# A second-layer bias as a two-row float32r product, and a PSUM copy moved from VectorE to ScalarE

## The diff under test

The bias b2 is split into a high part, whose low 12 bits are zero, and the rest; both stand as two float32r rows, and the weights are a 2 x 128 block of float32r ones. The copy of the turned attributes is taken from VectorE's list and put into ScalarE's, one quad further on than the gate beside it.

```diff
+def stack_halves(dve, link, K, out, x, high, low):
+    link.run(dve.tensor_scalar(high.bitcast(I32)[:, :], x.bitcast(I32)[:, :], -4096, None, ALU.bitwise_and))
+    link.run(dve.tensor_tensor(low[:, :], x[:, :], high[:, :], ALU.subtract))
+    link.run(dve.tensor_scalar(high[:, :], high[:, :], K.col3[0:2, 0:1], None, ALU.mult))
+    link.run(dve.scalar_tensor_tensor(out[:, :], low[:, :], K.col3[0:2, 1:2], high[:, :], ALU.mult, ALU.add))
...
-        b2_3 = sb("b2_3", [3, F], BF16)
+        b2_part = sb("b2_part", [2, F], F32R)
...
-                    pe.matmul(out, K.ones3[:, :], b2_3[:, :], start=True, stop=False)
+                    pe.matmul(out, K.ones_r[:, :], b2_part[:, :], start=True, stop=False)
...
+            def turn(q):                                   # ScalarE
+                act.wait_ge(turned, q + 1)
+                if not (isinstance(q, int) and q == 0):
+                    act.wait_ge(hidden_in, 2 * q)
+                act.activation(rbfT[:, :], psX[:, :], ACT.Copy).then_inc(rbfT_up, 1)
+
             def quad(q, s):
+                turn(q + 1)
                 gates(q, 0)
                 silus(q + 1, 1 - s)
                 gates(q, 1)
...
-            def turn(q):                                   # VectorE
-                dve.wait_ge(turned, q + 1)
-                if not (isinstance(q, int) and q == 0):
-                    dve.wait_ge(hidden_in, 2 * q)
-                dve.tensor_copy(rbfT[:, :], psX[:, :]).then_inc(rbfT_up, 1)
...
-                        turn(q + 2)
                         weigh(q + 1, 0, *at(1))
...
+        K.ones_r = sb("ones_r", [2, P], F32R)
```

More of the change, by code:

```diff
@@ L148, in _ @@
             link.run(dve.memset(K.eps[:, :], EPS))
+            link.run(dve.tensor_copy(K.ones_r[:, :], K.every[0:2, :]))
 def pad_edges(nc, S, K, M, src, dst):
@@ L1337, in pass_messages @@
         b1 = sb("b1", [P, 2])
-        b2 = sb("b2", [3, F])
-        b2_3 = sb("b2_3", [3, F], BF16)
-        part = sb("part", [3, F], BF16)
-        rest = sb("rest", [3, 2, F])
+        b2 = sb("b2", [2, F])
+        b2_high = sb("b2_high", [2, F])
+        b2_low = sb("b2_low", [2, F])
+        b2_part = sb("b2_part", [2, F], F32R)
         psX = ps("psX", [P, 512])
@@ L1365, in _ @@
                 .then_inc(weights_up, 16)
-            sp.dma_start(b2[:, :], b2_d.rearrange("(o f) -> o f", o=1).broadcast_to([3, F])).then_inc(weights_up, 16)
+            sp.dma_start(b2[:, :], b2_d.rearrange("(o f) -> o f", o=1).broadcast_to([2, F])).then_inc(weights_up, 16)
             sp.wait_ge(lists_up, 32)
@@ L1491, in _ @@
             act.wait_ge(weights_up, 80)
+            turn(0)
             silus(0, 0)
@@ L1501, in _ @@
             dve.wait_ge(weights_up, 80)
-            split_bias(dve, link, K, b2_3, b2, part, rest)
+            stack_halves(dve, link, K, b2_part, b2, b2_high, b2_low)
             dve.memset(acc[:, :], 0.0).then_inc(added, CREDIT)
@@ L1555, in _ @@
             halve(1, 0, 1, 0)
-            turn(0)
             halve(2, 0, 2, 0)
-            turn(1)
             for s in range(U // Q):
```

## The computation

```
gate = sigmoid(silu(rbf @ W1 + b1) @ W2 + b2)      # rbf: 64 attributes an edge, W2: 256 x 256
msg  = gate * h[src]
aggr = segment_sum(msg, dst)                       # then an update of every node
```

## Baseline

| | |
|---|---|
| time, median of 3 | 9481.33 us (9479.79 to 9487.67) |
| span of the profiled execution | 9460.8 us |
| busy share of the span: PE, PEld, DVE, ACT, POOL | 79%, 54%, 65%, 50%, 55% |
| message stage, 5400 to 9000 us: busy us of 3600, PE / DVE / ACT / POOL | 3335.82 / 2283.56 / 1111.11 / 1647.33 |
| mean granted TensorE clock in 5400 to 9000 us | 0.96 |
| granted clock in the attention layers, by slices | 0.6 to 0.7 for the most part |
| bias products (line 1440): count, mean | 1668, 278 ns |
| copies of turned attributes (line 1526), 6300 to 9300 us: count, mean | 338, 686 ns |

### Profiler output for the unedited kernel

One profiled execution on the slowest core, in us unless ns is written; L12 is line 12 of the kernel. 1 busy time (PEld: TensorE's weight loads), 2 busy tenths in 40 slices (PEclk: granted clock), 3 DMA queues, 4 the chain that ended last, 5 costly groups with the idle time before them and its releaser, 6 DMA issues. The chain is left out here.

```text
span 9460.8 us, 167081 instructions
## 1 busy us (share of the span) xinstructions
PE 7465.0 (79%) x30590; PEld 5066.4 (54%) x30591; DVE 6165.5 (65%) x17895; ACT 4709.1 (50%) x16247; POOL 5203.2 (55%) x5301
## 2 busy tenths in 40 slices
PE   0557777777765577777777319999999999999989
PEld 0434444444434344444444207777777777777778
DVE  3357777777765677777777776666666666666643
ACT  0347777777762577777777543222322232223222
POOL 1067777777761777777777434444444444444420
PEclk8766666776678677666666559999999999999999
DMA  3235555555552444444444543222332223323233
GB/s 57 98 113 149 147 149 148 150 149 148 149 142 110 118 128 128 130 129 128 128 131 128 157 149 85 80 80 78 82 81 80 79 79 80 82 80 80 79 93 107
DMA packets 752416, 1061.74 MB, mean 112 GB/s; under 512 B 451805, under 2 KB 540939, under 8 KB 750683
## 3 DMA queue, kind: packets, MB, share of 16 engines
q0 software_dynamic: 266736, 753.44, 28.2%
q1 hardware_dynamic: 485562, 307.90, 11.8%
q10 hardware_dynamic: 80, 0.02, 0.0%
HBM read 976.45 MB, written 137.16 MB: 118 GB/s over the span
## 5 line engine op out<-in xcount | busy, mean ns | idle before, releaser
L957 POOL DMA_INDIRECT attend_G<-table,attend_index x3392 | 3392.0, 1000 | 1171.4 <-issue 869.4
L1004 PE MATMUL attend_psP<-attend_G,attend_hot 128*128 128x260 f32 x6656 | 2835.6, 559 | 549.3 <-DVE all_acc L1132 173.3
L1039 ACT ACTIVATE attend_G<-attend_G 128x64 f32<-128x64 f32 x13312 | 3199.9, 334 | 6.8
L1400 POOL DMA_INDIRECT messages_G<-h,messages_index x1696 | 1656.6, 977 | 1828.5 <-PE messages_psP L1450 788.8
L1004 PEld LDWEIGHTS attend_psP<-attend_G,attend_hot 128*128 128x128 f32 x6656 | 1544.7, 263 | 1155.7 <-ACT attend_G L1039 706.1
L1442 PE MATMUL messages_psG<-messages_W,messages_hidden 128*128 128x256 f32 x6672 | 1888.9, 406 | 0.0
L1483 ACT ACTIVATE messages_gate<-messages_psG 128x512 f32<-128x512 f32 x834 | 497.9, 597 | 2063.0 <-PE messages_psG L1442 2063.0
L1136 DVE TENSOR_TENSOR all_acc<-all_acc,attend_psP 128x260 f32 x3120 | 1312.8, 421 | 192.5 <-DVE all_acc L1136 53.0
L1442 PEld LDWEIGHTS messages_psG<-messages_W,messages_hidden 128*128 128x128 f32 x6672 | 1133.7, 190 | 285.2 <-issue 0.7
L1534 DVE SCALAR_TENSOR_TENSOR messages_G<-messages_gate,messages_G 128x512 f32<-128x512 f32 x834 | 579.2, 695 | 857.4 <-ACT messages_gate L1483 842.5
L1552 DVE TENSOR_TENSOR all_acc<-all_acc,messages_psP 128x256 f32 x1664 | 696.5, 419 | 298.2 <-DVE messages_G L1534 177.1
(11 more groups left out here) (221 smaller groups left out, 7169.7 us busy)
## 6 DMA issues: line engine op xcount, KB each, us to landing
attend_local_b<-local_row SPq DMA_DIRECT2D x212, 512.0 KB
attend_G<-table,attend_index POOLq DMA_INDIRECT x3392
messages_rbf<-attr SPq DMA_DIRECT2D x1696, 32.0 KB
attr<-in_edge_attr_dram SPq DMA_DIRECT2D x104, 480.0 KB, 4.6
messages_G<-h,messages_index POOLq DMA_INDIRECT x1696
table<-project_row POOLq DMA_DIRECT2D x48, 520.0 KB, 3.4
h<-project_h POOLq DMA_DIRECT2D x24, 512.0 KB, 3.2
renew_hin<-h SPq DMA_DIRECT2D x24, 512.0 KB, 3.8
```

The lines of the kernel that those rows point to most:

```text
L957: pool.indirect_dma_start(G[:, p, u, :], None, M.table, bass.IndirectOffsetOnAxis(index[:, p, u:u + 1], 0))\
L1004: pe.matmul(psP[:, u % BANKS, 0:ROW], hot[:, p, u, :], G[:, p, u, :], start=True, stop=True).then_inc(summed, 1)
L1039: ins = act.activation(row, row, ACT.Copy, scale=G[:, p, u, h * HW + D:h * HW + HW])
L1400: pool.indirect_dma_start(G[:, p, u, :], None, M.h3, bass.IndirectOffsetOnAxis(index[:, p, u:u + 1], 0))\
```

## Expected

The prediction took TensorE to bound the message stage. Some 90 us more for bias loads, less 50 us of waits for the copy, gave about plus 40 us: 9,520 us, between 9,425 and 9,605.

## Measured

The edit cost 1.3% of the run time.

| | before | after |
|---|---|---|
| time, median of 4 | 9480.66 us (9479.79 to 9487.67) | 9606.65 us (9586.41 to 9612.81) |
| ratio | | 1.0126, 95% interval 1.0111 to 1.014 |
| span of the profiled execution | 9460.8 us | 9584.7 us |
| first load of `turn` to its last, line 1419 / 1428 | 5641.4 to 9072.4 us | 5637.2 to 9195.1 us |

The kernel is slower by 126 us. The stretch from the first `turn` to the last holds 3431.0 us before and 3557.9 us after, and these 126.9 us more are the whole difference of the spans (123.9 us): what runs ahead of it took 4.2 us less, what follows 1.2 us more.

The account below looks back on a forecast made before the run.

Parts of the forecast that it names:

- TensorE sets the pace: Message stage: TensorE busy nine tenths, VectorE six tenths, so the 0.69 us copy leaving VectorE buys nothing by itself.
- TensorE's waits for the copy, ahead of the W1 product: First layer's product: waits of 55.2 us (weight loads) and 21.6 us (products) should go; overlapping, counted as 50 us.
- the 0.33 us ahead of a bias load: Message stage: idle time before each bias weight load, put down to few rows, not bf16; expected to stay.
- The rival: Bias loads: the wait belongs to bf16, float32r is fetched ahead, about 9,030 us; chance of any faster result 0.29.
- its price of 0.27 us for each product: The rival's saving on each of 1,668 bias products, bringing about 9,030 us.
- The term that was mis-sized: Bias weight load as float32r: 0.03 to 0.08 us more each, 50 to 130 us over 1,668 products, 90 likeliest.
- the net of 40 us: Whole kernel: some 90 us lost on bias loads against 50 us of waits gone, about plus 40 us.

## Afterwards

### Why the prediction was wrong

The main cause of the slower kernel is the bias product's weight load. A float32r load of two rows by 128 columns takes 0.182 us, a bf16 load of three rows 0.091 us, and this load stands in the open, because its two or three rows stand among products of 128. From the start of a bias load to the next W2 load it is 0.31 us after the change and 0.21 before. 0.10 us times 1,668 products are about 170 us more; the copy's move gives about 48 us back; together about 122 us, against 126 measured.

- **That TensorE sets the pace** was right. VectorE's busy time fell by 268 us and the kernel became slower, with TensorE busy for all of the stretch from 6000 to 8500 us. With the copy moved alone the kernel went from 9485.97 to 9437.7 us, a ratio of 0.995 (0.9937 to 0.9964).
- **That TensorE's waits for the copy, ahead of the W1 product, go and are worth 50 us** was right: with the copy moved alone 48 us went, and a quad went from 8.22 to 8.12 us.
- **That the 0.33 us ahead of a bias load belong to its few rows and stay** was right, and it carried the direction. With two float32r rows the wait is 0.33 us as with three bf16 rows. With 128 rows, nearly all of them zero, it goes: the kernel took 8976.08 us with float32r and 8956.62 us with bf16, ratios of 0.9467 and 0.9443. With 64 rows the time stays where the copy's move alone puts it (0.9958 against 0.995), with 96 it falls as with 128 (0.9455). Few rows is not quite the word: a second three-row load right behind the first did not wait, and 64 rows did, so it is the change from 128 rows to 64 or fewer that waits. The rival, that bf16 is held back and float32r would be fetched ahead, is refuted by the change itself; its price of 0.27 us for each product came close to the 0.29 us that 128 rows gave back (9437.7 to 8956.62 us over 1,668).
- **The term that was mis-sized is the load: 0.03 to 0.08 us for each product were forecast, 90 us likeliest, and it is 0.10 us, 170 us.** These 80 us are nearly all of the gap between the net of 40 us forecast and the 126 measured. The forecast took 0.16 us for a float32r load from the transposes, four loads in 0.63 us. Those follow each other without a gap and are hidden, and a quarter of their stretch is a pace, not what one load takes where everything waits for it. It then leaned to the low side of the difference from 0.09 us. The trace of the kernel before had the better row: its 1,672 loads of 128 float32r rows have a mean of 192 ns each, the 128-row float32 ones of 190 or 191. These less 91 ns would have given 0.10 us.
- **That the 0.10 us are the load's and not the product's** is shown in two ways: the load's own record grew from 91 to 182 ns; and where the load is hidden, with 128 rows, float32r and bf16 differ by 19 us in all, and from one pair of W2 products to the next, with a bias product between, it is 0.98 us with both. That two rows cost no more than three is shown by two bf16 rows, with the third part of the bias left out and the copy moved: the load stays at 90 ns and the kernel at 0.9962 of the time before, where the copy's move alone gave 0.995.
- **The two halves are not quite a sum.** With the bias changed alone the kernel took 9627.69 us, 142 us more than the kernel before and not 170: with TensorE later, VectorE's copy held it up less, 32.6 us of waits ahead of the W1 loads in place of 56.2, which covers most of the 28 us. Once the copy is moved those waits are gone, and the bias then costs about 169 us (9437.7 to 9606.65).

The Trainium skill's page "TensorE: Matmul & The Clock Gate", section "Weight-path perf modes — Fast Weight Load (FWL) and DoubleRow", says that a fast weight load serves 128-column weights that are not FP32, with about twice the speed as measured there and no win for fp32. The traces here agree if float32r counts as FP32, which the page does not say: 91 ns for bf16 and 182 ns for float32r, by the same 128 columns. The Trainium skill's page "TensorEngine Tiling (Array Packing)", section "Key Properties", has "Mode switching requires drain", and its section "Available Configurations" lists row tilings of 32, 64 and 128 rows. The runs here agree with that if a product of 64 rows or fewer is taken for one of a smaller tiling, which no run shows directly: 64 rows wait and 96 do not.

### What to carry to other kernels

A small product between large ones costs its wait and its load beside its columns: look in the timeline for a short weight load that stands behind an idle time with no releaser, and give it the rows of its neighbours, with zeros, before changing its type. Here 128 rows took the kernel with the copy moved from 9437.7 to 8956.62 us, while the type change alone made the kernel before 142 us slower. The price of an exposed load is the duration of one load, not a share of a run of hidden ones.

### What was not expected of the hardware

- A load that goes from 128 rows to 64 or fewer waits until the product ahead of it is all but done, and the load that goes back waits as well: 0.33 us and 0.21 us around two three-row products, of which the second follows the first by 0.02 us. In the kernel after, the four bias loads of the quad read here start 0.07 us before the recorded end of the product ahead, which is a modelled one (7503.13 against 7503.20 us). A 128-row bf16 load started 0.38 us before it (7502.72 against 7503.10).
- 96 rows, 93 of them zero, are fetched ahead like 128 (8942.59 us); 64 rows are not (9421.36 us).
- Filling a bias product up to 128 rows costs nothing that shows: 256 columns take about 0.12 us of TensorE's time (7500.55 to 7500.67 us in the float32r kernel with 128 rows), and a bias product with its pair of W2 products comes to 0.98 us with 128 rows of either type, where it was 1.37 us after the change.
